# Six pairs of row maxima instead of eight ahead of the first self attention step, and the second half's norm and key products moved

## What was changed

- The maxima run 6 pairs ahead (`LEAD` 6) at first. Steps 0 and 1 take pair s+6, steps 2 and 3 take two pairs each, and from step 4 the lead is 8 as before.
- Two pairs go ahead of the second half's statistics on VectorE, which now stand at step -4 (`FIRST`), as does the first half's second value product on TensorE.
- The second half's normalization moves from VectorE to ScalarE (`act_norm`, scale and bias), for which GpSimd computes minus mean times rstd (`pool_shift`); it and the transposes stand at step -2.
- The second half's two key products (items 4 and 5) stand behind step 0 instead of at steps -4 and -3, and its two value products both in step 1, ahead of the transpose of round 1's maxima.
- The maxima of pairs 8 to 15 are reduced in pairs over banks 0 to 3 instead of singly over banks 0 and 1. The stores of items 4 and 5 are split around the row of round 1 in the DMA queue.

```diff
@@ -117,6 +117,7 @@
         nmin = sb("nmin", [P, 8], F32)
+        nmr = sb("nmr", [P, TPC], F32)
         nres = sb("nres", [P, 32], F32)
@@ -255,6 +256,7 @@
         A1 = [front(0, TPC, 1, 0, "l1_ln1_w", "l1_ln1_b", mi=0), front(TPC, TPC, 0, 2, "l1_ln1_w", "l1_ln1_b", mi=1)]
+        A1[1] |= stage(nm=2)
         P1 = plain(0, OT, 0, xa=0)
@@ -315,7 +317,15 @@
         MPR = QUAD * OT
-        LEAD = 8
+        LEAD, AHEAD = 6, 8
+
+        def step_pairs(s):
+
+            if s < 2:
+                return [s + LEAD]
+            if s < 4:
+                return [2 * s + 4, 2 * s + 5]
+            return [s + AHEAD] if s + AHEAD < NR * MPR // 2 else []
         C1 = stage(smax=NR * MPR, maxed=NR * MPR, msplit=4 * NR, t_ready=2 * NR, t_used=2 * NR, mdma0=8 * NR,
@@ -326,7 +336,7 @@
         STEPS1 = range(-LEAD, KPC * NR + 3)
-        SMAXED1 = NR * MPR // 2 - LEAD + 1
+        SMAXED1 = NR * MPR // 2 - AHEAD + 1
         P1_HALF = turn_out(NQ + NQ // 2 - 1) + 2
@@ -349,11 +359,11 @@
                 return (4, 5, 0, 1)[m % 4]
-            return m % 2 if m < NR * MPR // 2 else m % 4
+            return m % 2 if m < 2 * AHEAD else m % 4
 
...
 
-            return m < 2 * LEAD or m >= NR * MPR // 2
+            return m < 2 * LEAD or m >= 2 * AHEAD
 
@@ -688,6 +698,9 @@
                 join(pe, qst[c][q // 2], f"qstk{q // 2}_{c}")
+            if m == 2 * AHEAD + 2:
+
+                join(pe, vj[1], "vcopied")
             pe.wait_ge(*C1["maxed"].at(smax_before(m)))
@@ -709,17 +722,16 @@
 
-            def smax(e):
-                m = 2 * (s + LEAD) + e
-                if m < NR * MPR:
-                    pe_self_smax(pe, m)
             live = 0 <= s < KPC * NR
...
                 scores(0)
-            smax(0)
-            if live:
+            for k in step_pairs(s):
+                pe_self_smax(pe, 2 * k)
+                if live and k == step_pairs(s)[0]:
+                    scores(1)
+                pe_self_smax(pe, 2 * k + 1)
+            if live and not step_pairs(s):
                 scores(1)
-            smax(1)
             if 0 <= s - 1 < KPC * NR:
@@ -735,6 +747,8 @@
+
+        def pe_self_turns(pe, s):
             for r2 in range(NR):
@@ -864,6 +878,13 @@
 
+        def act_norm(act, f, last):
+            act.wait_ge(*f["nm"].at(2))
+            act.wait_ge(*last["tr"].at(CT))
+            for t in range(f.n):
+                nc.scalar.activation(XA[:, f.xa, t, :], X[:, f.t0 + t, :], ACT.Identity, scale=rstd[:, f.mi, t:t + 1],
+                                     bias=nmr[:, t:t + 1]).then_inc(f["xn"].sem, 1)
+
@@ -942,6 +963,9 @@
                                          ).then_inc(C1["exped"].sem, 1)
+            if s in A1_V:
+                for i in range(2):
+                    act_values(act, 1, i, 2 + i)
             r, kt = divmod(s - 1, KPC)
@@ -1146,16 +1170,18 @@
         def dve_self_step(dve, s):
-            m = 2 * (s + LEAD)
-            if m < NR * MPR and smax_paired(m):
+            for m in [2 * k for k in step_pairs(s)]:
+                if not smax_paired(m):
+                    continue
                 r, j = divmod(m, MPR)
...
             for e in range(2):
-                m = 2 * (s + LEAD) + e
-                if m < NR * MPR and not smax_paired(m):
+                for m in [2 * k + e for k in step_pairs(s)]:
+                    if smax_paired(m):
+                        continue
                     r, j = divmod(m, MPR)
@@ -1208,6 +1234,13 @@
 
+        def pool_shift(pool, f):
+            nc.gpsimd.tensor_tensor(nmr[:, 0:f.n], mv[:, f.mi, 0:f.n, 0], rstd[:, f.mi, 0:f.n], ALU.mult
+                                    ).then_inc(f["nm"].sem, 1)
+            pool.wait_ge(*f["nm"].at(1))
+            nc.gpsimd.tensor_scalar(nmr[:, 0:f.n], nmr[:, 0:f.n], -1.0, 0.0, ALU.mult, ALU.add
+                                    ).then_inc(f["nm"].sem, 1)
+
@@ -1374,8 +1407,9 @@
             rows1(0)
-            sp_store(sp, (4, 5))
+            sp_store(sp, (4,))
             rows1(1)
+            sp_store(sp, (5,))
             keys1(1, 4, 0)
@@ -1452,16 +1486,22 @@
             join(pe, F0, "gelu")
-            for i in range(2):
-                pe_values(pe, 0, i, 2 + i)
+            pe_values(pe, 0, 0, 2)
             pe.wait_ge(*it["res"].at(4))
...
             for s in STEPS1:
+                if s == FIRST:
+                    pe_values(pe, 0, 1, 3)
                 if s == 0:
...
                 pe_self_step(pe, s)
+                if s in A1_V:
+                    for i in range(2):
+                        pe.wait_ge(*it["res"].at(5 + i))
+                        pe_values(pe, 1, i, 2 + i)
+                pe_self_turns(pe, s)
                 if -LEAD < s < -1:
@@ -1469,15 +1509,12 @@
                     pe_transposes(P1, [0])
-                if s == A1_TR + 1:
+                if s == A1_TR:
                     join(pe, vj[0], "vcopied")
                     pe_norm_transposes(pe, A1[1])
-                if s in A1_MM:
-                    pe_item(pe, 4 + A1_MM.index(s))
-                if s in A1_V:
-                    i = A1_V.index(s)
-                    pe.wait_ge(*it["res"].at(5 + i))
-                    pe_values(pe, 1, i, 2 + i)
+                if s == A1_MM:
+                    pe_item(pe, 4)
+                    pe_item(pe, 5)
 
@@ -1600,22 +1637,23 @@
             for s in STEPS1:
-                if s == A1_TR + 1:
+                if s == A1_TR:
+                    act_norm(act, A1[1], A1[0])
+                act_self_step(act, s)
+                if s == A1_TR:
                     act.wait_ge(*F0["m1"].at(NC * HB))
                     join(act, A1[0], "xl")
-                    act_split(act, A1[1])
-                act_self_step(act, s)
-                if s == A1_MM[1]:
-                    for k in (4, 5):
-                        act_part1(act, k)
-                    for k in (4, 5):
-                        act_part2(act, k)
+                    act_split(act, A1[1], [0])
+                    act_split(act, A1[1], [1])
+                if s == A1_MM:
+                    act_part1(act, 4)
+                    act_part1(act, 5)
+                if s - 1 in (A1_MM, A1_MM + 1):
+                    act_part2(act, 4 + s - 1 - A1_MM)
                 if s == P1_HALF:
...
                     act_plain(act, P1, 0, OWN)
-                if s in A1_V:
-                    act_values(act, 1, A1_V.index(s), 2 + A1_V.index(s))
             act_plain(act, P1, 1, P)
@@ -1715,16 +1753,15 @@
             dve_mlp_out(dve, F0, 1, TPC)
-            join(dve, F0, "mev")
-            dve_stats(dve, A1[1], [(A1[0]["bn2"], TPC)])
             for s in STEPS1:
-                if s == A1_TR + 2:
-                    dve_xl(dve, A1[1])
+                if s == FIRST:
+                    join(dve, F0, "mev")
+                    dve_stats(dve, A1[1], [(A1[0]["bn2"], TPC)])
+                if s in (A1_TR + 1, A1_TR + 2):
+                    dve_xl(dve, A1[1], [s - A1_TR - 1])
                 dve_self_step(dve, s)
-                if s == A1_TR:
-                    dve_norm(dve, A1[1], [(A1[0]["tr"], CT)])
-                if s - 1 in A1_MM:
-                    dve_res(dve, 4 + A1_MM.index(s - 1))
+                if s in (A1_MM, A1_MM + 1):
+                    dve_res(dve, 4 + s - A1_MM)
             dve_plain(dve, P1)
@@ -1825,7 +1862,8 @@
             pool_rstd(pool, A1[1])
-            join(pool, A1[1], "xn")
+            pool.wait_ge(*A1[1]["rs"].at(1))
+            pool_shift(pool, A1[1])
             def weights_mlp1(k):
@@ -1836,11 +1874,12 @@
                         pool_values(pool, 0, i)
-                if s == A1_MM[1]:
+                if s == A1_MM:
                     pool_part3(pool, 4)
+                if s in A1_V:
                     pool_part3(pool, 5)
-                if s in A1_V:
-                    pool_values(pool, 1, A1_V.index(s))
+                    for i in range(2):
+                        pool_values(pool, 1, i)
                 if s == 6:
@@ -1875,7 +1914,7 @@
 
-A1_TR, A1_MM, A1_V = -6, (-4, -3), (1, 3)
+A1_TR, A1_MM, A1_V, FIRST = -2, 0, (1,), -4
 
```

## The program it belongs to

```python
def _mha(q_in, kv_in, wq, bq, wk, bk, wv, bv, wo, bo):
    b = q_in.shape[0]
    q = (q_in @ wq.T + bq).reshape(b, -1, HEADS, HD).transpose(0, 2, 1, 3)   # HEADS 16, HD 16
    k = (kv_in @ wk.T + bk).reshape(b, -1, HEADS, HD).transpose(0, 2, 1, 3)
    v = (kv_in @ wv.T + bv).reshape(b, -1, HEADS, HD).transpose(0, 2, 1, 3)
    scores = jnp.einsum('bhqd,bhkd->bhqk', q, k) * HD ** (-0.5)
    p = jax.nn.softmax(scores, axis=-1)
    o = jnp.einsum('bhqk,bhkd->bhqd', p, v)
    ...
h = _layernorm(x, ln1_g, ln1_b)
x = x + _mha(h, h, sa_wq, sa_bq, sa_wk, sa_bk, sa_wv, sa_bv, sa_wo, sa_bo)
```

## The kernel as it stood

| | before |
|---|---|
| time, median of 3 runs | 258.71 us (257.76 to 259.52) |
| profiled execution, its own time | 256.08 us |
| span of its slowest core | 253.6 us (cores 249.1 to 253.6) |
| TensorE busy | 232.6 us (92%) |
| VectorE busy | 143.7 us (57%) |
| ScalarE busy | 131.4 us (52%) |
| GpSimd busy | 99.1 us (39%) |
| chain that ended last | TensorE 70%, VectorE 13%, issue 6%, DMA 4% |

### Its profile

The page is one execution under the profiler, slowest core; times in us unless marked ns, Lnnn a source line. Parts: engine busy times, 40 slices in busy tenths (PEclk is TensorE's granted clock), DMA queues, the critical chain, the costliest instruction groups (busy, mean ns, idle before and its releaser), DMA issues.

```text
span 253.6 us, 4452 instructions; the slowest of 8 cores (249.1 to 253.6 us)
## 1 busy us (share of the span) xinstructions
PE 232.6 (92%) x1633; PEld 148.0 (58%) x1633; DVE 143.7 (57%) x281; ACT 131.4 (52%) x243; POOL 99.1 (39%) x158
## 2 busy tenths in 40 slices
PE   7799899989899999999997979999998879899994
PEld 5543333336469899978983625544443345665693
DVE  2564424346745556655477675677896334774431
ACT  2223744554763465466633255678887731364461
POOL 3467371535192399330011342561486405400300
PEclk9999999999999999999999779999999999999999
DMA  5991220400001000003649634150440000000001
GB/s 125 258 350 49 83 83 0 142 27 4 0 0 18 0 0 3 0 0 87 185 134 234 143 100 130 35 145 3 166 169 2 1 3 0 1 3 0 3 0 41
DMA packets 7175, 17.28 MB, mean 68 GB/s; under 512 B 1078, under 2 KB 4739, under 8 KB 6323
## 3 DMA queue, kind: packets, MB, share of 16 engines
q1 hardware_dynamic: 7155, 17.01, 23.4%
HBM read 14.63 MB, written 2.23 MB: 66 GB/s over the span
## 4 chain that ended last, share of the span: by engine, by line
PE 70%; DVE 13%; issue 6%; DMA 4%; POOL 2%; ACT 2%; SPq 1%; DVEq 0%; POOLq 0%; ACTq 0%
PE PS L733 5%; PE PS L707 5%; PE PS L406 5%; PE PS L407 4%; PE PS L408 4%; PE PS L692 4%; PE PS L581 4%; DVE nmax L1154 4%; DMA QS<-weights_ctx 4%; PE PS L606 3%; PE PS L523 3%; PE PS L519 3%; PE PS L520 3%; PE PS L619 3%; PE PS L398 2%
## 5 line engine op out<-in xcount | busy, mean ns | idle before, releaser
L943 ACT ACTIVATE PTG<-PS 128x512 f32<-128x512 f32 x64 | 34.9, 596 | 4.9 <-PE PS L707 4.5
L1154 DVE TENSOR_REDUCE nmax<-PS 128x2 f32<-128x1024 f32 x24 | 29.0, 1220 | 7.1 <-PE PS L692 7.0
L1059 DVE TENSOR_TENSOR GHL<-PTG,GHL 128x512 fp32r<-128x512 f32 (+1 forms) x23 | 16.9, 733 | 19.9 <-ACT GHL L878 19.9
L1205 POOL TENSOR_SCALAR var_eps<-mv 128x4 f32<-128x4 f32 (+1 forms) x8 | 1.9, 237 | 67.0 <-DVE mv L978 29.9
L692 PE MATMUL PS<-STK,QS 112*128 112x512 bf16 x64 | 23.8, 395 | 1.8 <-DVE nmax L1154 1.8
L707 PE MATMUL PS<-QS,STK 115*128 115x256 bf16 x128 | 24.1, 281 | 1.2 <-DVE nmax L1154 1.2
L733 PE MATMUL PS<-PTG,VWT 128*32 128x256 f32 x256 | 20.7, 395 | 1.2 <-ACT OS L891 0.8
L1081 DVE TENSOR_REDUCE hmax<-PS 128x8 f32<-128x616 f32 x16 | 12.6, 798 | 15.2 <-PE PS L581 15.2
L907 ACT ACTIVATE PARTS<-PS 77x1024 f32<-77x1024 f32 x16 | 15.5, 1016 | 11.1 <-issue 9.3
L871 ACT ACTIVATE PTG<-PS,colv 128x512 f32<-128x512 f32 (+1 forms) x24 | 14.8, 617 | 12.0 <-PE PS L408 10.2
L1221 POOL TENSOR_TENSOR X<-X,rowv 128x256 f32<-128x256 f32 x22 | 17.3, 813 | 9.1 <-DVE XTL L994 5.0
(11 more groups left out here) (185 smaller groups left out, 507.9 us busy)
## 6 DMA issues: line engine op xcount, KB each, us to landing
STK<-k_parts SPq DMA_DIRECT2D x8, 384.0 KB, 4.6
PARTS<-weights_mlp SPq DMA_DIRECT2D x2, 1024.0 KB, 5.3
VWT<-weights SPq DMA_DIRECT2D x1, 1792.0 KB, 15.1
VWT<-weights SPq DMA_DIRECT2D x3, 512.0 KB, 3.5
k_parts<-PARTS SPq DMA_DIRECT2D x12, 128.0 KB
QS<-q_parts SPq DMA_DIRECT2D x4, 384.0 KB, 6.3
X<-x SPq DMA_DIRECT2D x2, 512.0 KB, 7.6
rowv<-rows SPq DMA_DIRECT2D x1, 896.0 KB, 16.1
```

What stands on the lines that cost most here:

```text
L943: nc.scalar.activation(PT[:, k % EXPS, :], PS[:, st_bank(s, e), :], ACT.Exp, scale=SCALE).then_inc(C1["exped"].sem, 1)
L1059: nc.vector.tensor_tensor(GL[:, i % GEL, 0:n], GF[:, i % 2, 0:n], GH[:, i % GEL, 0:n].bitcast(F32), ALU.subtract).then_inc(F["gl"].sem, 1)
L1154: nc.vector.tensor_reduce(nmax1[:, c, q, j:j + 2], PS[:, smax_bank(m):smax_bank(m) + 2, :], AX.X, ALU.max, negate=True).then_inc(C1["maxed ...
```

## Timing with the edit

The kernel now needs 2.0% more time.

The changed kernel is slower: 262.38 us (median of 4 runs, 261.39 to 263.96) against 258.24 us (median of 4 runs, 257.65 to 259.52), a ratio of 1.0201 with a 95% interval of 1.0156 to 1.0247. Some executions of any kernel show a lower granted clock on one die and take longer, and every ratio in this document is taken from the others alone.

What follows compares the result with a forecast made beforehand. Between the first layer's last product and step 4, a chain of VectorE reductions was taken as the bound, not TensorE's work. 6.2 us gained, less 2.8, 0.9 and 0.4, gave 2.1 us: 256.6 us, range 254.0 to 260.0.

Steps and rivals of the forecast that it cites:

- Step 0 earlier by 6.2 us: Ahead of step 0: with less VectorE work there, step 0 was put at 143.2 instead of 149.4, 6.2 us earlier.
- pair 5: On VectorE ahead of step 0: this pair of maxima, with the low part, was to end near 142.3.
- 2.8 us for the key products: On TensorE between steps 0 and 4: twelve key matmuls at 0.23 us give back 2.8 us.
- 0.9 us for the maxima: On TensorE between steps 0 and 4: four matmuls of maxima give back 0.9 us.
- The same loss of clock as before: Ahead of step 0 and in the key products: about the same clock loss, with 0.4 us taken off the gain.
- Nothing changes behind step 4: Behind step 4: work unchanged in amount, TensorE nearly full, so the gain should last to the end.
- The way to a slower kernel that I named: Late second row costs 2 us at step 4, late keys 2.5 at step 8: 261.1 us; slower by over 1%: 0.17.

## Afterwards

### Why the prediction was wrong

The cause first. Step 0 is the first with score products, and it needs the row of round 0: the maxima of that round, sent by DMA into the query tile. The change leaves TensorE idle ahead of step 0 while this row is on its way, with the two key products, whose input is all but ready, behind that wait; they then run in the steps, for a part at half clock, and all that is made of them leaves late. With the two products, and what the other engines do for them, put one step earlier, ahead of step 0, the changed kernel took 254.61 us instead of 262.38, a ratio of 0.984 (0.976 to 0.992) to the kernel before. The whole loss lies between the first maxima and step 12; from step 24 to the end all kernels take 61.3 to 61.7 us.

Where it comes from, in the chain of waits of the slowest core after the change (start, us, what):

```profile
145.49 1.23 DVE nmax L1179
146.71 1.36 issue
148.07 0.38 PE PS L720 x2
...
149.88 0.43 PE PS L426
...
152.32 0.23 PE PS L426
...
158.67 0.62 ACT PARTS L870
159.36 1.17 POOL PARTS L1247
160.55 0.57 SPq L1327
161.16 2.18 DMA QS<-nrow
...
166.94 4.39 DMA QS<-nrow
171.38 0.39 PE PS L720 x2
```

One key matmul takes 0.43 us up to 152 us and 0.23 behind it. That is the clock's lower level of 1.2 GHz and its upper one of 2.4 GHz. The Trainium skill, "TensorE: Matmul & The Clock Gate", section "Wait — 56ns, not 53.3ns?", gives 426.7 and 215.7 ns from start to start for 512 columns at the two levels; the trace agrees at the lower level and lies a little above it at the upper one. Behind the products stand the cast on ScalarE, the last part on GpSimd, its store in the queue, and only then row 1, which step 4 awaits: its copy was ready at 158.8 us, and it was issued at 161.2. Row 2 stands behind the key loads and takes 4.4 us.

**Step 0 earlier by 6.2 us: wrong, mis-sized.** I forecast that step 0, whose second part had waited for the last pair of maxima, would run on at 143.2 instead of 149.4. The 149.4 was read on the slowest core, which half clock ahead of step 0 had made 1.6 us later than the others. Counted from the first maxima, that point stood at 18.04 us on it and at 16.49 in the median, and after the change at 14.15. The first maxima themselves came 1.05 us sooner behind the first layer, so the gain was 3.4 us on an undisturbed core, 2.8 less than forecast.

Two terms of that step were too small. The row left nearly as early as forecast, 0.8 us sooner behind the first layer's last product against 0.9. But from its issue to step 0 I had allowed 4.1 us for the loads ahead of it, and it took 4.2 to 6.1 us on the eight cores. On core 1 that was 5.0 us, and 2.1 us with two pairs of query loads moved behind it. The Trainium skill, "DMA: Bandwidth & Descriptors", section "Queues, rings and completion order", says that each DMA engine consumes its descriptors in ring order; by that, a row of 6 KB issued behind the query loads waits for them, and the two traces agree. The other term is the pair of maxima (pair 5) that waits on VectorE for the low part of the normalized input. I had it end at 142.3; on core 1 it ended at 145.3, of which 0.9 us is that core's later first layer, after VectorE had stood idle for 4.2 us until ScalarE's high part came:

```profile
143.47 0.69 DVE L1018 TENSOR_TENSOR XTL<-XF,XTH 128x512 fp32r<-128x512 f32 x1 [4.24 <-ACT XTH L828]
```

With the row out of the way, this pair was what TensorE waited for next, 1.3 to 2.1 us on every core, and the point where step 0 runs on came only 0.8 us earlier.

**2.8 us for the key products and 0.9 us for the maxima: the products right as work, too small as time.** Leaving out ten of the twelve key matmuls took 2.2 us off steps 0 to 4 and 2.0 us off the time, 0.22 us each against 0.23 as forecast. But their place costs more than they do: the move ahead of step 0 won 7.8 us. The term of the maxima was not measured by itself.

**The same loss of clock as before: wrong.** I read clocks of 0.84 and 0.85 on one core. In the steps from 0 to 4, four cores of eight before lost 1.7 us to half clock and four none, and ahead of step 0 only the slowest did. After the change all eight lost 1.7 us or more in the steps, and ahead of step 0 six lost 1.7 us too and a seventh 1.0. In the kernel with dummies put into the idle time, cores at full clock took 13.7 us from step 0 to step 4 and the others 15.3. The idle time grew: ahead of step 0 TensorE stood 3.9 to 6.6 us idle on each core, 2.1 before.

**Nothing changes behind step 4: wrong.** Steps 4 to 12 took 15.4 us after the change and 13.2 before. With row 1's transpose and copy put ahead of the value products they took 13.3 us, and the time fell by 2.2 us to 260.15. So the chain of row 1, store, keys and row 2 is that part. The way to a slower kernel that I named was that row 1 stands behind both value products and behind the key product's store, and that the second half's keys are stored later. It was right for row 1, but all cores waited 0.6 us for it at step 4 and not 2. At step 8 they waited 0.4 to 2.5 us, for row 2 behind the loads of those keys and not for the keys themselves, which I had put at 2.5 us. It also lacked the clock.

**The parts added up.** In the median, 1.0 us was won ahead of the first maxima and 0.7 us from there to step 0's first scores, and steps 0 to 4 cost 3.9 us, 4 to 8 1.4 us, 8 to 12 0.8 us: 4.4 us in all, where the time grew by 4.1. The spread adds to it: with the products ahead of step 0 the eight spans lay within 249.6 and 252.0 us, after the change within 254.2 and 259.3. That is 5.1 us between the medians and 7.3 between the slowest cores, and the slowest counts. What each of the parts costs alone is not settled, since they feed each other: with dummies in the idle time the half clock ahead of step 0 was gone, half clock delays the products, and these delay row 1 and the keys. And the place behind step 0 is not dear by itself: in the kernel before, the products and their parts alone moved behind step 0 made it no slower (256.59 us, ratio 0.994 with 0.990 to 0.998). There TensorE's wait right ahead of step 0 was 0.3 to 1.3 us, and after the change 1.6 to 4.3. That this difference is what makes the place dear is the likely reading but not shown by itself, as the kernels also differ in the number of pairs ahead, the normalization and the place of the value products.

### What to carry to other kernels

Ahead of a wait for a transfer, put the work whose input is ready first; here TensorE waited with such work behind it and paid for the wait and again for the work. Before moving an operation later, follow all that is made of it down to the DMA queue, where a store that is not ready holds back a small transfer that the next stage needs. Read a step's time on several cores, counted from one event, as the slowest core may show a clock's loss that the others don't have.

### What was not expected of the hardware

- Cores that do the same work with the same waits do not all fall to half clock: in the kernel before, the granted clock in steps 0 to 4 fell for the equivalent of 1.7 us on four cores and not at all on four, with the same 1.5 to 1.6 us of idle time on each. The four took 11.9 to 12.2 us for these steps and the others 10.7.
- The clock falls again in the middle of the steps: on core 1 after the change, TensorE waited 2.5 us for row 2 at step 8, and the products right behind it took 0.63 us instead of 0.38, with a mean clock of 0.83 in the ten microseconds from 170.
- A row of 6 KB took 4.2 to 6.1 us from issue to the matmul that awaits it with two pairs of query loads issued just ahead of it, and 2.1 to 2.5 us with them behind it, on the four cores that then still had to wait for it.
